# Value products in batches of two units instead of four in an attention stage

## What was changed

Before, a batch is four units' value products, called at units 5, 9, 13 and, for the last, unit 1 of the next head; it ends with the products of ones of one or two pairs. Now a batch is two units' value products, called at every odd unit, and every other batch is followed by the products of ones for two pairs. The projection halves, which before were moved only off units with remainder 1 by four, now all stand at even units. ScalarE copies the previous head's sums at unit 4 instead of 6. At the end of the last head, the products of ones of its last two pairs both stand behind the filling matmuls.

```diff
-        HALF_AT = [t + (t % 4 == 1) for t in apart]
+        HALF_AT = [t + t % 2 for t in apart]
...
-                        if n and u == 6:
+                        if n and u == 4:
                             out_parts(n - 1, (h - 1) % G)
...
-                for u in range(4 * j, 4 * j + 4):
+                for u in (2 * j, 2 * j + 1):
                     weighted(g, n, h, u)
-                if j:
-                    sums(n, h, 2 * j - 1)
-                sums(n, h, 2 * j)
+                if j in (2, 4, 6):
+                    sums(n, h, j - 2)
+                    sums(n, h, j - 1)
...
-                        if u == 5 and n:
+                        if u == 1 and n:
+                            batch(n - 1, UN // 2 - 1)
+                        elif u % 2 and u > 1:
+                            batch(n, (u - 3) // 2)
+                        if u == 3 and n:
+                            sums(n - 1, (h - 1) % G, UN // 2 - 2)
                             sums(n - 1, (h - 1) % G, UN // 2 - 1)
-                        if u == 1 and n:
-                            batch(n - 1, 3)
-                        elif u % 4 == 1 and u > 1:
-                            batch(n, u // 4 - 1)
...
-            batch(NG * G - 1, 3)
-            pe.wait_ge(s["p_ready"], NG * G * UN)
+            batch(NG * G - 1, UN // 2 - 1)
             keep_busy(pe, keep, ps_e[0], 4)
+            sums(NG * G - 1, G - 1, UN // 2 - 2)
             sums(NG * G - 1, G - 1, UN // 2 - 1)
```

## The computation

```python
def _attn(q, k, v):
    s = jnp.einsum('bhqd,bhkd->bhqk', q, k) * SCALE      # 16 heads of 32, 256 queries, 4080 keys
    p = jax.nn.softmax(s, axis=-1)
    return jnp.einsum('bhqk,bhkd->bhqd', p, v)
...
q = _ln((x @ Wq + bq).reshape(b, s1, H, HD), qn_w, qn_b)
kv = jnp.concatenate([y_main @ Wk + bk, y_main @ Wv + bv], axis=-1)
k = _ln(kv[..., :HD], kn_w, kn_b)
v = kv[..., HD:]
ctx = _attn(qT, k.transpose(0, 2, 1, 3), v.transpose(0, 2, 1, 3))
...
return ctx @ Wo + bo
```

## The kernel as it stood

| what | value |
|---|---|
| time, median of 3 runs | 780.74 us (778.27 to 782.87) |
| time of the profiled execution | 779.68 us |
| span of the profiled execution | 778.0 us |
| granted TensorE clock, mean | 0.951 |
| busy TensorE matmul | 687.5 us (88%) |
| busy VectorE | 489.8 us (63%) |
| busy ScalarE | 370.3 us (48%) |
| busy GpSimd | 285.6 us (37%) |
| busy TensorE matmul, 240 to 270 us and 270 to 300 us | 28.75 and 24.27 of 30 us |
| busy VectorE and ScalarE, 240 to 270 us | 20.90 and 18.78 of 30 us |
| all named waits of TensorE, 120 to 400 us | 23.9 us |
| of these on the row maxima | 3.5 us |

### Profiler output for the unedited kernel

How to read it: one execution, slowest core, us unless ns; L and a number is a source line. 1 busy time by engine, 2 the same in 40 slices (tenths; PEclk the granted TensorE clock), 3 DMA queues, 4 the chain that set the end, 5 groups by cost and what they waited for, 6 DMA issues and landing times. The chain is left out here.

```text
span 778.0 us, 13820 instructions
## 1 busy us (share of the span) xinstructions
PE 687.5 (88%) x5281; PEld 524.3 (67%) x5281; DVE 489.8 (63%) x906; ACT 370.3 (48%) x695; POOL 285.6 (37%) x230
## 2 busy tenths in 40 slices
PE   4885699987999979999879988979979889999997
PEld 2773377754677755767546555559945789999986
DVE  4877557755576766677556974235862457777774
ACT  2465145655456655566545454515741434444441
POOL 1375147755476865487445643410000100000000
PEclk9997599998999999999989999999999899999999
DMA  9462722323332215322138443111800403444300
GB/s 251 120 234 66 176 62 46 68 48 89 88 67 62 47 52 132 67 63 65 23 91 217 123 86 122 43 72 67 227 1 0 120 1 117 149 141 151 115 1 28
DMA packets 49086, 71.97 MB, mean 93 GB/s; under 512 B 18414, under 2 KB 30110, under 8 KB 48894
## 3 DMA queue, kind: packets, MB, share of 16 engines
q1 hardware_dynamic: 43710, 64.81, 31.6%
q10 hardware_dynamic: 5312, 6.29, 3.2%
HBM read 40.79 MB, written 5.00 MB: 59 GB/s over the span
## 5 line engine op out<-in xcount | busy, mean ns | idle before, releaser
L526 POOL TENSOR_TENSOR probs_room<-probs_room 128x512 f32<-128x512 f32 x128 | 167.1, 1322 | 184.4 <-PE ps_o L1112 161.9
L625 ACT ACTIVATE probs_room<-ps_e 128x512 f32<-128x512 f32 x256 | 148.9, 600 | 152.0 <-PE ps_e L1092 150.2
L727 DVE TENSOR_REDUCE row_max<-ps_m 128x1 f32<-128x512 f32 (+1 forms) x256 | 168.8, 684 | 73.4 <-PE ps_m L1063 71.8
L1063 PE MATMUL ps_m<-k_stack,q_group 96*128 96x512 f32 (+1 forms) x256 | 117.4, 472 | 17.1 <-DMA k_stack<-k_T_lo 7.6
L1092 PE MATMUL ps_e<-q_group,k_stack 99*128 99x256 f32 x512 | 112.4, 306 | 7.0 <-ACT probs_room L625 5.4
L1092 PEld LDWEIGHTS ps_e<-q_group,k_stack 99*128 99x128 f32 x512 | 91.0, 197 | 38.4 <-issue 18.3
L497 POOL TENSOR_TENSOR k_rstd<-k_var,minus_half 128x16 f32<-128x16 f32 x32 | 95.2, 2975 | 2.5
L1063 PEld LDWEIGHTS ps_m<-k_stack,q_group 96*128 96x128 f32 x256 | 50.1, 200 | 51.8 <-DVE row_max L727 21.1
L1112 PE MATMUL ps_o<-probs_room,ones_hd 128*32 128x256 f32 x512 | 54.2, 410 | 1.1 <-POOL probs_room L526 1.1
L1102 PE MATMUL ps_o<-probs_room,v_new 128*32 128x256 f32 x512 | 43.9, 438 | 0.0
L952 PE MATMUL ps_kt<-w_group,ctx_T_hi 128*128 128x256 f32 x216 | 39.3, 283 | 0.0
(11 more groups left out here) (354 smaller groups left out, 1412.0 us busy)
## 6 DMA issues: line engine op xcount, KB each, us to landing
k_stack<-k_T_hi SPq DMA_DIRECT2D x128, 128.0 KB, 2.4
k_stack<-k_T_lo SPq DMA_DIRECT2D x64, 128.0 KB, 2.4
down_rows<-L_ffn_down_proj_w SPq DMA_DIRECT2D x8, 704.0 KB
v<-ctx SPq DMA_DIRECT2D x8, 512.0 KB, 5.3
gate_rows<-L_ffn_gate_proj_w SPq DMA_DIRECT2D x8, 512.0 KB, 4.1
up_rows<-L_ffn_up_proj_w SPq DMA_DIRECT2D x8, 512.0 KB, 5.3
x<-L_attn_W_in ACTq DMA_DIRECT2D x14, 256.0 KB, 4.0
w_scratch<-k_stack SPq DMA_DIRECT2D x1, 2048.0 KB, 8.9
```

Of the source, the lines that this page charges most:

```text
L526: pool.tensor_tensor(prs[:, pair % 2, :], probs(n * UN + 2 * j), probs(n * UN + 2 * j + 1), ALU.add).then_inc(s["pair_ready"], 1)
L625: act.activation(probs(i), ps_e[u % 2][:], ACT.Exp).then_inc(s["p_ready"], 1)
L727: dve.reduce_max(mx[:, t, kb:kb + 1], ps_m[u % 2][:, 0:keys_in(kb)], AX.X).then_inc(s["mx_ready"], 1)
L1063: pe.matmul(ps_m[u % 2][:, 0:m], qg[0:3 * HD, h, t * P:(t + 1) * P], kst[h % 2][0:3 * HD, kb * BK:kb * BK + m], start=True, stop=True).the ...
```

## A guess before measuring

The prediction took TensorE to bound the attention stage. 19 us for added switches less 13 us of waits made 6 us slower, so 786 us, with a range of 773 to 798.

## Timing with the edit

New time over old: 1.0059, so slower.

| kernel | median | ratio to before, 95% interval |
|---|---|---|
| before | 780.88 us (20 runs) | |
| with the change | 785.19 us (20 runs, 779.9 to 796.11) | 1.0059 (1.0036 to 1.0081) |

The account below looks back on a forecast made before the run.

Parts of the forecast that it names:

- 19 us for 64 more switches: On TensorE in the attention stage: 4 more groups a head, 64 in 16 heads at 0.3 us, add 19 us.
- 13 us of waits given back: TensorE's waits in the attention stage, about 35 us over the whole stage: 12 to 14 us go.
- TensorE bounds the attention: Attention stage: TensorE is busy 28.75 of 30 us from 240 us on, VectorE and ScalarE near 20.
- The price of a switch: On TensorE, between full-width and 32-column matmuls of ps_o: in and out together cost about 0.3 us.
- spreading the work over odd and even units: Batches at odd units, halves at even: bursts of 1.4 us become 0.45 or 0.9, so TensorE waits less.
- The other side named: Switch cost mostly an artefact of modelled starts, 0.1 us: 6 us added, 13 removed, about 774 us; no own chance.

## Looking back

### Why the prediction was right, and which step of it was not

The changed kernel takes 785.19 us against 780.88, a ratio of 1.0059 (1.0036 to 1.0081). Forecast were 786 us, as 19 us for 64 more switches less 13 us of waits given back. The direction is right for the reason given. The main cause is the cost of more switches on TensorE between full-width and 32-column matmuls, on the engine that bounds the stage: with each old batch merely cut in two in its place, the same products take 9.0 us more (ratio 1.0116), and with the products of ones set apart too, 32 us more (1.0411). That the size came out too is partly luck, because the traces confirm neither 19 nor 13.

- That TensorE bounds the attention was right. In two heads at full clock it is busy 52.85 of 56.45 us before and 55.45 of 58.25 us after.
- The price of a switch, said to be 0.3 us, was about right in those heads: 0.33 us of busy time each with the change, and 0.24 us with the old batches only cut. The 0.3 us lie in a late start of the next full-width matmul, a late batch and a slow first matmul behind. The Trainium skill, page "TensorEngine Tiling (Array Packing)", section "Key Properties", states that a change of the tiling mode drains the engine. The traces agree as far as they go, since the time is lost only where the shape changes; the draining itself no row shows.
- The sum over the stage is less sure than the price. 64 switches at 0.24 to 0.33 us would be 15 to 21 us, an estimate from two heads. Over the whole kernel TensorE is busy 20.6 us longer with the batches cut (708.1 against 687.5), but only 8.7 us longer with the change (696.2). In the next two heads of the same group 8 more switches added 1.47 us, and not 2.60. Part of the difference is the clock, which the profiled kernel before had lower in two of three groups.
- The step that failed is the 13 us given back, and the reason given for it: that spreading the work over odd and even units takes away the waits for exponentials, row maxima and keys. Of these only the one on the exponentials went, 5.4 to 0 us. The one on row maxima rose from 4.6 to 6.2 us, on the keys from 7.4 to 11.3 and on the minus maximum from 5.3 to 7.4. The waits on the keys' transfers fell from 6.6 to 3.6. All waits together fell by 4.8 us, not by 13. And spreading isn't what removes even the one on the exponentials: with the batches cut in two in the same unit, it fell to 0.9 us as well. Added work on TensorE fills the gaps in which it ran ahead of ScalarE.
- The rest between the estimated work and the 4.6 us is open. In the first three groups of the traces the change gains only where the kernel before ran at a lower clock: the last two heads' stretches of the first three groups took 52.21, 46.72 and 50.19 us before, at mean granted clocks of 0.90, 1.00 and 0.90, and 49.99, 47.77 and 46.90 after, at 0.93, 0.96 and 0.96. That is one execution of each kernel. Over 28 executions before and 20 after, the mean clocks are 0.952 and 0.954, which is worth about 1 us, so the clock can't have given back much of the median's time.
- The halves at even units were counted as part of the spreading. With only the halves moved, on the old batches, the kernel is 6.7 us slower (ratio 1.0086). About 4 us of it go with a lower clock, 0.945 against 0.953 in the mean; the traces have only 1.5 us more up to the end of the attention. With the new batches but the old halves the kernel is 11.3 us slower (1.0145). The two parts don't add: 6.7 and 11.3 against 4.6 together. One half of the three moved ones accounts for the gain on the new batches. At unit 11 it stood ahead of the batch and its products of ones, and so held back GpSimd's pair buffer, then its 2.91 us power, then a pair, for 1.33 us of TensorE's time in each of three groups and 1.77 us of that head's in the second group. With this half alone at unit 12, and the new batches, the kernel takes 785.66 us (1.0058), like the whole change.
- The other side named, a switch of 0.1 us and about 774 us, is ruled out by the kernel with the products of ones apart too, which has some 128 more switches, would then be about 13 us slower, and is 32. The kernel with the batches only cut is 5 to 13 us slower, which alone doesn't exclude 6.

### What to carry to other kernels

Cutting a packed batch costs two changes of tile shape, one into it and one out of it, here 0.24 to 0.33 us of TensorE for the pair at full clock, so count batches, not matmuls, when TensorE bounds the stage. Added work on the bounding engine first fills its waits, so the first cut looks cheap (9 us for 63 more batches) and the second doesn't (23 us for about as many again). When a filler is placed beside work that frees another engine's buffer, put the filler behind it: one projection half of 1.5 us ahead of it, in each of three groups, cost the kernel 5 to 7 us. Before two stretches are compared, count their instructions and look at their clocks.

### What was not expected of the hardware

The granted clock differed between stretches of nearly the same work in the same order: 0.90, 1.00 and 0.90 in the last two heads' stretches of three groups of the kernel before, which took 52.21, 46.72 and 50.19 us. In the kernel before, TensorE waited 1.0 us for the keys' transfer in the group at 1.00 and 2.6 and 3.0 us in the other two. Which comes first is not settled: in the third group two of the three parts at 1.2 GHz (from 378.1 and 391.7 us) lie ahead of that wait, which ends at 404.1 us. From one execution of the kernel before to the next, the mean clock went from 0.941 to 0.962 and the time from 783.59 to 773.89 us.
